# Twelve-head attention: the steps behind it taken into its loop, batch element by batch element, and expert weights loaded in two halves

## The chip, the cores and the metric

The kernel runs on one core of a Trainium2 chip. The metric is the device time of one execution in microseconds (us), and the smaller the better. Engines are named as in the profile: PE is TensorE, DVE is VectorE, ACT is ScalarE, POOL is GpSimd and SP is SyncE, whose queue here only issues DMAs.

## What is computed

The reference is a chain of small transformer parts on four batch elements. A patch tokenizer with two layers of linear attention gives 256 tokens of 192 channels each; 32 text tokens are joined to them (288 tokens). Then follow, each added to the residual `h`: a twelve-head attention with head mixing; a block with a plain twelve-head attention and a mixture of eight experts, two for each token; an attention normalised over a whole batch element; and a mixture of eight experts, one for each token. The change touches the second of these:

```python
h = _layernorm(x, ln1_g, ln1_b)
qkv = h @ qkv_w.T                      # 12 heads of 16
attn = softmax(q @ k^T * scale)
a = attn @ v
a = a @ proj_w.T + proj_b
x = x + a
h2 = _layernorm(x, ln2_g, ln2_b)
logits = h2 @ gate_w.T + gate_b        # 8 experts
top_val, top_idx = top_k(logits, 2)
score = softmax(top_val)
out = sum over e of cw[:, e] * (gelu(h2 @ w1[e].T + b1[e]) @ w2[e].T + b2[e])
return x + out
```

## The kernel before

Every engine has its own hand-written program, and semaphores tie them together. Everything is float32 save the routing masks.

**The twelve-head loop.** A batch element has 288 tokens, in three tiles of 96 rows. The scores are made for 21 tokens and six heads at a time: one matmul gives 126 rows (21 tokens by six heads) by 288 keys. 14 such steps cover the tokens, two groups of heads make 28 steps for a batch element, and four elements 112 steps (`NU`). In step `u` POOL has made the masked queries (`qb`, L1857), up to four steps ahead; PE makes the scores of step `u` (`row_scores`, L669) into one of three banks; DVE takes the row maxima (L1461), ACT the exponential (L1117) into one of four row buffers (`P_rows`); PE transposes the rows of step `u - 2` in three pieces (`turn_rows`, L679); and the turned rows of step `u - 3` are copied into `PT`, by ACT in even and by DVE in odd steps (`keep_rows`, L1099 and L1439). `PT` has three regions of `big`, one for each of the last three groups of heads. Four heads at a time, `outputs` (L695) multiplies the turned weights with the values, in three parts laid on three steps; ACT copies the result (`keep_outputs`, L1107), PE turns it (`turn_outputs`, L706, bank 7), and DVE divides it by the row sums (`divide_outputs`, L1447 and L1448) into `y96`. `output_step(u)` says which of these falls in step `u`: for a batch element the first group of outputs comes in steps 17 to 21, the others in 31 to 40, each counted from its first step, so beside the next element's steps. A loop of 125 steps covers all.

**Behind the loop.** When all is divided, PE turns the attended rows of all four elements (`turn96_of`, L537), ACT copies them into `yT` (L1027), PE projects them (L731), DVE adds each result to `z` (`add_projection`, L1342), which already holds the first norm and the projection's bias (made by POOL ahead of the loop, L1846, `bias_added`). Statistics follow (`ln_stats`, L1211 to L1217), POOL's power -1/2 (`power`, L1789), the normalised rows (`ln_apply`, L1227), PE's transposes (L537) again, ACT's copies with gain and shift (L1029), the gate logits (`logits`, L741), DVE's sum with the bias (L1637), the eight sorted values and their indices (`experts_of_tokens`, L1481 and L1484), and the addition of `z` to the residual `h` (`add_attended`, L1631), half of the tiles at a time. Each matmul group takes the next of eight banks in turn (`claim`). Then comes `route(0)` (L1491 to L1567): one-hots, counts by PE (L768, L769), prefix sums and the slots of the tokens. POOL gathers the tokens of a slot from DRAM (`gather`, L1873), and `mixture(0)` runs the experts, two tiles of 128 slots in each turn of its loop.

**The expert weights.** SP's queue issues the loads in order. `load_w1(0)` (L1952) brings the first weights of all eight experts, 4608 KB in six DMAs, into `big`, where `PT` lay; it waits for the last addition of the projection (L1973). Then come the token stores, when the last norm is done: two of 864 KB, since each token stands twice in `tokens` (L1983). Then the four experts of the second weights that did not fit beside the loop's values (L1986; 579 KB each; the other four are loaded long before). PE waits for all second weights before it turns the first slots, DVE for all first weights before it places the first of them, POOL for the token stores before it gathers.

## Time and profile before

| what | us |
|---|---|
| median of 3 runs | 1041.54 |
| the three runs | 1042.57, 1026.77, 1041.54 |
| the profiled execution's own time | 1031.97 |
| its span in the profile | 1029.9 |
| PE busy in the span | 905.7 |
| DVE busy | 525.5 |
| ACT busy | 425.8 |
| POOL busy | 257.7 |

The span is the time from the first to the last instruction that the profile shows; the execution's own time has 2.1 us around it. Times in rows are counted from the span's start. The twelve-head loop runs from about 532 to 659.5, the part behind it up to the routing to 684, the routing to 702.

### The profile page before, as it was taken

To read this page: it belongs to the slowest core of one execution; us is meant where nothing else is said; L and a number is where in the kernel's file an instruction comes from. 1 tells how busy PE (TensorE), PEld (TensorE's weight loads), DVE (VectorE), ACT (ScalarE), POOL (GpSimd) and SP (SyncE) were. 2 spreads that over 40 slices of the span, in tenths; PEclk is the share of its full clock that TensorE was granted. 3 is DMA by queue.
4 is the path that set the end of the run, shared out by engine and by line. 5 is a ranking of instruction groups with operands and counts; after the bars stand their busy time and mean duration, and the time that the engine had idled before them with its cause. 6 is when DMAs were issued, how large, how long until landed. Compare 5 with 4: busy or idle time off the path is not lost.

```text
span 1029.9 us, 20932 instructions
## 1 busy us (share of the span) xinstructions
PE 905.7 (88%) x7268; PEld 737.8 (72%) x7269; DVE 525.5 (51%) x1674; ACT 425.8 (41%) x1148; POOL 257.7 (25%) x388
## 2 busy tenths in 40 slices
PE   7689899779999999998699999865999948875996
PEld 3359659657888888887576666655999946764995
DVE  0386486574444645445446666585343362365333
ACT  0253563413554544544136656321555413321552
POOL 1100100152332323321313333102444320002431
PEclk9899898979999999999899999956999966986998
DMA  9800000020000000000000000095111175032112
GB/s 355 253 1 1 1 0 1 1 93 1 1 2 2 2 2 2 2 2 2 1 1 2 1 2 2 1 183 187 44 43 42 38 161 101 1 131 113 45 40 85
DMA packets 27996, 50.07 MB, mean 49 GB/s; under 512 B 4476, under 2 KB 21740, under 8 KB 27020
## 3 DMA queue, kind: packets, MB, share of 16 engines
q1 hardware_dynamic: 23756, 40.55, 13.4%
q0 software_dynamic: 4160, 8.46, 2.6%
q8 instruction: 50, 0.82, 0.3%
q14 instruction: 30, 0.25, 0.1%
HBM read 41.13 MB, written 7.86 MB: 48 GB/s over the span
## 4 chain that ended last, share of the span: by engine, by line
PE 78%; DVE 14%; DMA 3%; issue 2%; ACT 2%; POOL 0%; SPq 0%; ACTq 0%; DVEq 0%; POOLq 0%
PE bank L587 11%; PE bank L836 8%; PE bank L596 7%; PE bank L669 6%; PE bank L799 6%; PE bank L605 4%; PE bank L679 3%; PE bank L809 3%; PE bank L555 3%; PE bank L412 3%; PE bank L695 2%; DVE st L1211 2%; PE bank L446 2%; PE bank L472 2%; PE bank L537 2%
## 5 line engine op out<-in xcount | busy, mean ns | idle before, releaser
L587 PE MATMUL bank<-low,qg 96*120 96x288 f32 x464 | 133.4, 410 | 0.5 <-DVE low L1332 0.5
L1789 POOL TENSOR_TENSOR rstd<-ve,mhalf 96x3 f32<-96x3 f32 (+1 forms) x44 | 35.2, 800 | 315.3 <-DVE ve L1217 315.3
L1825 POOL TENSOR_TENSOR qg<-low,wlT 96x240 f32<-96x240 f32 x116 | 68.8, 595 | 161.3 <-PE bank L587 143.8
L1372 DVE TENSOR_REDUCE nm<-bank 120x1 f32<-120x288 f32 x116 | 53.1, 458 | 109.6 <-PE bank L587 108.2
L1048 ACT ACTIVATE pt<-bank,nm 120x288 f32<-120x288 f32 x116 | 58.1, 501 | 108.3 <-DVE nm L1372 107.9
L596 PEld LDWEIGHTS bank<-wms,pt 121*96 121x96 f32 x696 | 84.9, 162 | 16.6 <-issue 0.6
L596 PE MATMUL bank<-wms,pt 121*96 121x120 f32 x696 | 90.1, 265 | 0.4 <-ACT big L1059 0.4
L587 PEld LDWEIGHTS bank<-low,qg 96*120 96x120 f32 x464 | 76.7, 183 | 18.0 <-issue 2.1
L836 PE MATMUL bank<-low,big 128*128 x504 | 87.5, 329 | 0.7 <-ACT big L1134 0.7
L836 PEld LDWEIGHTS bank<-low,big 128*128 128x128 f32 x504 | 81.6, 189 | 3.8 <-issue 3.8
L669 PE MATMUL bank<-low,qg 96*126 96x288 f32 x224 | 75.8, 421 | 0.9 <-DVE low L1332 0.9
L1117 ACT ACTIVATE yT<-bank,nm 126x288 f32<-126x288 f32 x112 | 55.7, 500 | 46.1 <-DVE nm L1461 45.9
L1134 ACT ACT_TABLE_LOAD x21 | 26.9, 1283 | 107.1 <-PE bank L809 107.1
L1461 DVE TENSOR_REDUCE nm<-bank 126x1 f32<-126x288 f32 x112 | 50.4, 453 | 40.0 <-PE bank L669 39.7
L1873 POOL DMA_INDIRECT big<-tokens,slot_row x42 | 46.3, 1102 | 96.8 <-DVE slot_row L1566 45.8
L1574 DVE COPY low<-big 128x1152 f32 x42 | 31.9, 762 | 71.5 <-PE bank L799 68.3
L1134 ACT ACTIVATE big<-bank,low 128x128 f32<-128x128 f32 x252 | 67.9, 397 | 0.9 <-issue 0.3
L799 PE MATMUL bank<-big,low 128*128 128x128 f32 x504 | 67.0, 284 | 0.4 <-DVE big L1588 0.4
L1857 POOL TENSOR_TENSOR qg<-low,hmask 96x126 f32<-96x126 f32 x112 | 43.9, 393 | 92.8 <-PE bank L669 92.6
L799 PEld LDWEIGHTS bank<-big,low 128*128 128x128 f32 x504 | 62.0, 196 | 3.6 <-DVE big L1588 0.8
L1882 POOL DMA_INDIRECT results<-big,slot_row x42 | 41.5, 987 | 70.3 <-DMA results<-big,slot_row 42.7
L679 PEld LDWEIGHTS bank<-ident,yT 126*96 126x96 f32 x336 | 39.5, 126 | 21.4 <-ACT yT L1117 3.9
(242 smaller groups left out, 1676.9 us busy)
## 6 DMA issues: line engine op xcount, KB each, us to landing
low<-in_ew SPq DMA_DIRECT2D x16, 579.0 KB, 7.4
big<-in_patches SPq DMA_DIRECT2D x7, 1024.0 KB, 13.1
big<-in_ew SPq DMA_DIRECT2D x4, 1152.0 KB, 13.6
big<-in_ew SPq DMA_DIRECT2D x4, 768.0 KB, 19.6
tokens<-y SPq DMA_DIRECT2D x3, 864.0 KB, 18.0
z<-results SPq DMA_DIRECT2D x8, 216.0 KB, 4.0
low<-in_qkv_w SPq DMA_DIRECT2D x2, 768.0 KB, 10.5
big<-in_ew SPq DMA_DIRECT2D x4, 384.0 KB, 12.1
```

Source lines behind the costliest of these rows:

```text
L587: mm = pe.matmul(bank[v % 3][0:MR, 0:N], qg[v % 4][0:r, k, :], kT[0:r, k, N * b:N * b + N], start=(k == 0), stop=(k == CK - 1))
L596: mm = pe.matmul(bank[3 + v % 2][0:CP, MR * c:MR * c + MR], pt[v % 4][:, CP * c:CP * c + CP], wms[v % 4][:, :], start=True, stop=True)
L669: pe.matmul(bank[u % 3][0:HC * n, 0:N], qb[u % 4][:, 0:HC * n], kT[0:CP, o, N * b:N * b + N], start=True, stop=True).then_inc(mh_s, 1)
L679: mm = pe.transpose(bank[3 + u % 3][0:CP, HC * n * c:HC * n * (c + 1)], P_rows[u % 4][0:HC * n, CP * c:CP * c + CP], ident[0:HC * n, 0:HC ...
L799: mm = pe.matmul(half[p][q][:, f, :], w1s[p][:, 128 * (HH * q + f):128 * (HH * q + f) + 128], xsT[p][:, 1 - q, :], start=(first and f == 0 ...
L836: mm = pe.matmul(bank[6 + p][:, 0:C], hidS[p][:, f, :], w2all[:, bass.ds(e, 1), C * f:C * f + C], start=(f == 0), stop=(f == FC - 1))
L1048: act.activation(pt[v % 4][0:MR, :], bank[v % 3][0:MR, 0:N], ACT.Exp, bias=nm[v % 4][0:MR, :], accum_out=sums[v % 4][0:MR, :]).then_inc(tk ...
L1117: act.activation(P_rows[u % 4][0:HC * n, :], bank[u % 3][0:HC * n, 0:N], ACT.Exp, bias=nm[u % 4][0:HC * n, :]).then_inc(mh_exp, 1)
L1134: ins = act.activation(hidS[p][:, f, :], bank[2 + 2 * p + q][:, 128 * (f % HH):128 * (f % HH) + 128], func, bias=w2all[:, bass.ds(e, 1), F ...
L1372: dve.tensor_reduce(nm[v % 4][0:MR, :], bank[v % 3][0:MR, 0:N], AX.X, ALU.max, negate=True)\
L1461: dve.tensor_reduce(nm[u % 4][0:HC * n, :], bank[u % 3][0:HC * n, 0:N], AX.X, ALU.max, negate=True).then_inc(mh_max, 1)
L1825: pool.tensor_tensor(qg[u][0:CP, :, :].rearrange("p k (h n) -> p k h n", h=H), qT[0:CP, :, n0:n0 + RT].unsqueeze(2).to_broadcast([CP, CK, ...
```

## The change

The steps behind the loop are laid into it. `BATCH_STEPS` gives, counted from a batch element's first step, where each falls; the elements 0, 1 and 2 are so worked on beside the next element's steps, and element 3 in 17 steps that are added at the end and hold nothing else. Elements 0 to 2 use bank 7 for each of these groups, one after the other; element 3 has a bank for each (`BANK_AT_END`). The turned rows are kept in a buffer for one element (`turned_pair`). POOL's power for the second norm is called ahead of the queries of step 52 of the element. The addition of `z` to `h` is made for each element behind its norm, the last one's in the routing. SP loads the first weights of experts 0 to 3 when the outputs of element 2 are made and those of 4 to 7 when the last outputs are made; the token stores go by batch element. The regions of `PT` are taken in another order, so that the one over experts 0 to 3 is free first. DVE waits for `bias_added` ahead of the loop.

```diff
+BATCH_STEPS = {43: ("turn", 0), 44: ("turn", 1), 46: ("proj", 0), 47: ("proj", 1), 48: ("proj", 2), 51: ("norm", 0),
+               53: ("gain", 0), 54: ("gain", 1), 57: ("gate", 0)}
+BANK_AT_END = {("turn", 0): 0, ("turn", 1): 1, ("proj", 0): 2, ("proj", 1): 3, ("proj", 2): 4, ("gain", 0): 5,
+               ("gain", 1): 0, ("gate", 0): 1}
-W1_LOADS = 6
+W1_LOADS = [12, 6]
+NU_END = NU + BT * CK + 2
...
-              for i in range(3)]
+              for i in (1, 2, 0)]
+        turned_pair = yT[0:CP, N * 6:N * 8].rearrange("p (c n) -> p c n", c=CK)
...
+        def batch_bank(b, stage, i):
+            return bank[7] if b < B - 1 else bank[BANK_AT_END[stage, i]]
...
             def turn_outputs(k):
+                b, G = divmod(k, HG)
                 if k:
                     pe.wait_ge(mh_oT, k)
+                if b and G == 0:
+                    pe.wait_ge(ap_added, NT * b)
+                elif b and G == 1:
+                    pe.wait_ge(al_kept, b)
...
+            def turn_attended(b, c):
+                if c == 0:
+                    pe.wait_ge(mh_oT, HG * b + HG)
+                    if b == B - 1:
+                        pe.wait_ge(mh_exp, NU)
+                elif b < B - 1:
+                    pe.wait_ge(ao_kept, CK * b + c)
+                for i in range(NT):
+                    mm = pe.transpose(batch_bank(b, "turn", c)[0:CP, CP * i:CP * i + CP],
+                                      y96[:, NT * b + i, CP * c:CP * c + CP], ident[0:CP, 0:CP])
+                mm.then_inc(ao_mm, 1)
+            def project_attended(b, i):
+                if i == 0:
+                    pe.wait_ge(ao_kept, CK * b + CK)
+                elif b < B - 1:
+                    pe.wait_ge(ap_added, NT * b + i)
+                for k in range(CK):
+                    mm = pe.matmul(batch_bank(b, "proj", i)[0:CP, 0:C], turned_pair[:, k, CP * i:CP * i + CP],
+                                   wproj96[:, k, :], start=(k == 0), stop=(k == CK - 1))
+                mm.then_inc(ap_mm, 1)
+            def turn_for_gate(b, c):
+                if c == 0:
+                    pe.wait_ge(ln_y, B * POWER[8] + b + 1)
+                    if b < B - 1:
+                        pe.wait_ge(mh_oT, HG * (b + 1) + 1)
+                elif b < B - 1:
+                    pe.wait_ge(ag_kept, CK * b + c)
...
+            def first_logits(b):
+                pe.wait_ge(ag_kept, CK * b + CK)
...
-            for u in range(NU + 13):
+            for u in range(NU_END):
...
+                for b, stage, i in batch_steps(u):
...
+            def keep_attended(b, c):
+                act.wait_ge(ao_mm, CK * b + c + 1)
+                act.activation(turned_pair[:, c, :], batch_bank(b, "turn", c)[0:CP, 0:N], ACT.Copy).then_inc(ao_kept, 1)
+            def keep_for_gate(b, c):
+                act.wait_ge(ag_mm, CK * b + c + 1)
+                act.activation(turned_pair[:, c, :], batch_bank(b, "gain", c)[0:CP, 0:N], ACT.Identity,
+                               scale=vec96[:, 2, c:c + 1], bias=vec96[:, 3, c:c + 1]).then_inc(ag_kept, 1)
...
+            dve.wait_ge(bias_added, 1)
+            for u in range(NU_END):
...
+                for b, stage, i in batch_steps(u):
+                    if stage == "proj":
+                        add_projected(b, i)
+                        if i == NT - 1:
+                            dve.wait_ge(ap_added, NT * b + NT)
+                            ln_stats(z, three(b), CP)
+                    elif stage == "norm":
+                        ln_apply(8, b, z, y96, three(b), CP)
+                        if b < B - 1:
+                            add_attended(b)
+                    elif stage == "gate":
+                        first_experts(b)
...
+                if u - 52 >= 0 and (u - 52) % (CK * BT) == 0:
+                    b8 = (u - 52) // (CK * BT)
+                    power(B * 8 + b8, range(NT * b8, NT * b8 + NT), CP)
...
-                    sp.wait_ge(dve_evac, free_at[("proj", R_P1, B - 1, NT - 1)])
-                    load_w1(0)
-                    sp.wait_ge(ln_y, B * 8 + B)
+                    for b in range(B):
+                        if b == B - 2:
+                            sp.wait_ge(mh_o, HG * (B - 1))
+                            load_w1(0, 0, EX // 2)
+                        elif b == B - 1:
+                            sp.wait_ge(mh_o, HG * B)
+                            load_w1(0, EX // 2, EX)
+                        sp.wait_ge(ln_y, B * 8 + b + 1)
+                        for c in range(CHOICES[0]):
+                            r0 = T * c + N * b
+                            sp.dma_start(tokens[0][r0:r0 + N, :].rearrange("(t p) c -> p t c", p=CP),
+                                         y96[:, NT * b:NT * b + NT, :]).then_inc(tokens_out[0], 16)
+                    load_w2(0, [e for e in range(EX) if e not in past_values])
```

`add_projected`, `first_experts` and `add_attended` are the old operations for one element, with the new semaphores.

## Rows read from the trace of the kernel before

**Rows 1.** Busy time of each engine in 15 us of the loop; then clock, DMA share.
```profile
core 0: us, PE busy (x) PEld busy (x) DVE busy (x) ACT busy (x) POOL busy (x), PEclk, DMA share, GB/s
575.00:590.00 15.00, 15.00 (x104) 10.20 (x103) 10.35 (x26) 10.04 (x23) 5.85 (x16) 1.00 0.00 1
```

**Rows 2.** Timeline (start, length) of bare steps of the loop.
```profile
588.20 0.39 POOL L1857 TENSOR_TENSOR qg<-low,hmask 96x126 f32<-96x126 f32 x1 [0.41 <-PE bank L669]
588.27 0.65 PE L669 MATMUL bank<-low,qg 96*90 96x288 f32 x2
...
588.96 0.45 DVE L1461 TENSOR_REDUCE nm<-bank 90x1 f32<-90x288 f32 x1 [0.35 <-PE bank L669]
...
589.09 0.65 PE L669 MATMUL bank<-low,qg 96*126 96x288 f32 x2
589.34 0.54 DVE L1439 COPY big<-bank 96x378 f32<-96x378 f32 x1
...
589.79 0.44 DVE L1461 TENSOR_REDUCE nm<-bank 126x1 f32<-126x288 f32 x1
```

**Rows 3.** Chain that ended last (start, length), one step of two batch elements.
```profile
576.54 0.52 PE bank L669 x2
...
607.64 0.52 PE bank L669 x2
```

**Rows 4.** Timeline of VectorE, a division and the copy behind it.
```profile
567.40 0.23 DVE L1447 RECIPROCAL o_rec<-bank 96x12 f32<-96x12 f32 x1 [0.20 <-PE bank L706]
...
567.94 0.54 DVE L1439 COPY big<-bank 96x378 f32<-96x378 f32 x1
```

**Rows 5.** Chain that ended last, from the loop's end to the first gather.
```profile
659.57 2.19 PE bank L537 x24
661.75 1.97 PE bank L731 x12
...
664.13 0.89 DVE st L1211 x3
...
665.55 0.79 DVE z L1342 x3
...
673.99 0.87 DVE y L1227 x3
...
674.90 1.20 PE bank L537 x6
...
678.90 1.79 PE bank L741 x12
...
681.87 1.35 DVE h L1631
...
684.23 0.17 DVE s L1644
...
702.53 4.91 DMA big<-tokens,slot_row
```

**Rows 6.** Timeline behind the loop, GpSimd's power and ScalarE's copies with gain.
```profile
665.63 0.85 POOL L1789 TENSOR_TENSOR rstd<-ve,mhalf 96x3 f32<-96x3 f32 x1 [17.49 <-DVE ve L1217]
...
678.46 1.07 ACT L1029 ACTIVATE yT<-bank,vec 96x288 f32<-96x288 f32 x2 [1.73 <-PE bank L537]
```

**Rows 7.** Busy time by stretch behind the loop, columns as in rows 1.
```profile
657.00:661.00 4.00, 2.67 (x34) 1.85 (x25) 0.58 (x2) 1.35 (x5) 0.00 (x0) 1.00 0.00 0
673.00:675.00 2.00, 0.98 (x7) 0.88 (x7) 1.78 (x9) 0.36 (x1) 0.91 (x1) 0.50 0.66 161
```

**Rows 8.** Timeline, SP's issue of first weights and token stores.
```profile
672.57 7.24 SPq L1958 DMA_DIRECT2D big<-in_ew  x6
...
679.85 11.47 SPq L1984 DMA_DIRECT2D tokens<-y  x2
```

**Rows 9.** Stretches of the DMA engines (us, clock, DMA share, GB/s).
```profile
676.00:680.00 4.00, 0.50 1.08 240
...
704.00:707.50 3.50, 0.50 0.68 273
```

**Rows 10.** DMA issues of the page: the gathers, KB each left out, us to landing.
```profile
big<-tokens,slot_row POOLq DMA_INDIRECT x42, 2.7
```

More of the change, by code:

```diff
@@ L708, in turn_outputs @@
                 mm.then_inc(mh_e, 1)
-            for u in range(NU + 13):
+            def turn_attended(b, c):
[25 more added lines that the diff above has]
+                    pe.wait_ge(ag_kept, CK * b + c)
+                for i in range(NT):
+                    mm = pe.transpose(batch_bank(b, "gain", c)[0:CP, CP * i:CP * i + CP],
+                                      y96[:, NT * b + i, CP * c:CP * c + CP], ident[0:CP, 0:CP])
+                mm.then_inc(ag_mm, 1)
+            def first_logits(b):
+                pe.wait_ge(ag_kept, CK * b + CK)
+                for i in range(NT):
+                    for k in range(CK):
+                        mm = pe.matmul(batch_bank(b, "gate", 0)[0:CP, EX * i:EX * i + EX],
+                                       turned_pair[:, k, CP * i:CP * i + CP], gate_w[0][:, k, :],
+                                       start=(k == 0), stop=(k == CK - 1))
+                mm.then_inc(al_mm, 1)
+            for u in range(NU_END):
                 if u < NU:
@@ L720, in _ @@
                         turn_outputs(k)
[L722 to L733 removed]
+                for b, stage, i in batch_steps(u):
+                    if stage == "turn":
+                        turn_attended(b, i)
+                    elif stage == "proj":
+                        project_attended(b, i)
+                    elif stage == "gain":
+                        turn_for_gate(b, i)
+                    elif stage == "gate":
+                        first_logits(b)
+            pe.wait_ge(al_kept, B)
             def logits(s, n, b):
@@ L859, in mixture @@
                                    start=True, stop=True), "dve")
-            for b in range(B):
-                pe.wait_ge(ln_y, B * POWER[8] + b + 1)
-                turn96_of(8, b)
-                if b:
-                    logits(0, 8, b - 1)
-            logits(0, 8, B - 1)
             mixture(0)
@@ L1451, in divide_outputs, with experts_of_tokens, add_attended, add_projected @@
                     .then_inc(mh_oT, 1)
-            for u in range(NU + 13):
+            def experts_of_tokens(tiles):
+                for t in tiles:
+                    ins = dve.max(top[:, t, :], lg[:, t, :])
+                link(ins)
+                for t in tiles:
+                    ins = dve.max_index(topi[:, t, :], top[:, t, :], lg[:, t, :])
+                link(ins)
+            def add_attended(b):
+                dve.tensor_tensor(h[:, NT * b:NT * b + NT, :], h[:, NT * b:NT * b + NT, :], z[:, NT * b:NT * b + NT, :],
+                                  ALU.add)
+            def add_projected(b, i):
+                t = NT * b + i
+                dve.wait_ge(ap_mm, t + 1)
+                dve.tensor_tensor(z[:, t, :], z[:, t, :], batch_bank(b, "proj", i)[0:CP, 0:C], ALU.add)\
+                    .then_inc(ap_added, 1)
+            def first_experts(b):
+                dve.wait_ge(al_mm, b + 1)
+                dve.tensor_tensor(lg[:, NT * b:NT * b + NT, :],
+                                  batch_bank(b, "gate", 0)[0:CP, 0:NT * EX].rearrange("p (t e) -> p t e", t=NT),
+                                  row[0:CP, R_GB:R_GB + EX].unsqueeze(1).to_broadcast([CP, NT, EX]),
+                                  ALU.add).then_inc(al_kept, 1)
+                dve.wait_ge(al_kept, b + 1)
+                experts_of_tokens(three(b))
+            dve.wait_ge(bias_added, 1)
+            for u in range(NU_END):
                 if 3 <= u < NU + 3 and (u - 3) % 2:
@@ L1499, in route @@
                 if s == 0:
-                    add_attended(range(TT // 2, TT))
+                    add_attended(B - 1)
                 ps = take(("count", s))
@@ L1894, in mixture @@
                     scatter(n + 1)
-            for b in range(B):
+            for b in range((NU - 52 + CK * BT - 1) // (CK * BT), B):
                 power(B * 8 + b, range(NT * b, NT * b + NT), CP)
```

81 lines of the change are left out of this document (26 added, 55 removed).

## The prediction

> **What bounds the kernel now.** I read the page first, then busy time by stretch, then the steps of the twelve-head loop one by one, and last the chain that ended last over the stretch that the change takes apart.
>
> In the loop TensorE is the bound: in a stretch of 15 us it is busy for 15.00, VectorE for 10.35, ScalarE for 10.04, GpSimd for 5.85, at a granted clock of 1.00 [rows 1]. The timeline of single steps says the same without trusting busy time: a bare step (scores, three transposes) begins 0.81 us after the one before (588.27 to 589.09), again and again [rows 2]. A step with output matmuls takes twice that, and a batch element of 28 steps 31.1 us (576.54 to 607.64, the same step of two elements [rows 3]). VectorE works back to back at 0.38 us for a row maximum and 0.45 for a copy of transposed rows [rows 2], and a copy falls to it in every second step: 0.6 us of each 0.81. So it has about 0.2 us to spare in a bare step, and no more.
>
> After the loop comes a serial part. The last division ends at 659.5; then the attended rows are turned, projected, normalised, turned again and gated, four batch elements one behind the other, and the routing begins at 684.23 [rows 5]: 24.7 us. The chain of waits lies on TensorE first and then on VectorE, whose statistics, additions and norms of four elements follow each other.
>
> Meanwhile the DMA engines fill up. The expert weights are issued from 672.57 and the token stores from 679.85 (their issue alone takes 11.47 us [rows 8]); the rest of the second weights follows them. From 676 to 704 the DMA engines are full (seven windows of 4 us, share 1.05 to 1.09; the first stands here), and they run dry between 704 and 707.5, share 0.68 [rows 9]. The first gather, issued at 702.53, therefore needs 4.91 us until TensorE goes on [rows 5], where the median gather lands in 2.7 [rows 10].
>
> **The tail, what goes.** In the new order only the last batch element is left when the loop ends. Its chain from 659.5: six transposes and two copies by ScalarE, until about 660.8; six projection matmuls with their additions, 2.6 us as from 661.5 to 664.13, so 663.4; statistics 1.42 (664.13 to 665.55) [rows 5]; GpSimd's power 0.85 [rows 6] and hand-overs, 665.85; norm 0.87 [rows 5], 666.75; the first half of the transposes with hand-over 0.8 (half of 1.20 [rows 5] and 0.2), the two copies with gain 1.07 [rows 6], so 668.7; twelve passes of gate logits 1.79; sum with bias, top values and indices 1.0 (683.22, the end of the addition, to 684.23) [rows 5] with hand-over, 671.8. That is 12.4 us before 684.23. If TensorE has fallen to 1.2 GHz for all of it, projection and transposes cost some 2.2 more; if it holds 2.4 GHz the logits cost 1 less: 10.2 to 13.4.
>
> The routing itself (684.23 to 702.53) is a VectorE chain that keeps its length. What changes is the queue of transfers. Before, 4608 KB of first weights, 1728 KB of tokens and 2316 KB of second weights had to pass in 34 us. Now half of the first weights goes in the last quarter of the loop and the token stores of three elements earlier. Left behind the loop are 2304 + 432 + 2316 = 5052 KB, at the same rate 20 us. SP may issue the second half when the last outputs are made, some 1.7 before the last division ends (657.8), the last element's tokens at 666.8 (a quarter of the data: 2.9 us of issue at most), then the second weights from 669.7; all 5052 KB end near 678 by the rate, near 680 where the last 2316 KB (9 us) queue behind their issue. The gather now comes at 690.1, so 10 us of cover lie over that load; without it the old wait returns, at most 2.4 us. With an empty queue I take the median 2.7 for the 4.91: 2.2 us; bounds 0 and 2.4. Tail together: 12.4 + 2.2 = 14.6 us less (bounds 10.2 and 15.8).
>
> **The loop, what comes.** Nothing can hide work on an engine that is full, so I charge TensorE's part whole. Per batch element, at the loop's clock: six transposes 0.55 (24 in 2.19), six projection matmuls 1.97, six transposes 0.55 [rows 5], logits. These show only at 1.2 GHz, 1.79 [rows 5]; half of that, 0.9, is the floor; I take 1.1. Together 4.2 us, for three elements 12.5 (11.9 to 14.6).
>
> Then the queues of the others. VectorE executes in order, and TensorE can turn rows of step u only when their maximum and exponential of step u are done, two steps after the scores. I walk the steps that carry the work of one element, from the end of the third projection matmul (P, in step 48). VectorE: hand-over 0.2, addition 0.36 and statistics 1.42 [rows 5], six row maxima of steps 49 to 54 at 0.38, three copies at 0.45 [rows 2], a division 0.54 (567.40 to 567.94 [rows 4]), the norm 0.87, the residual addition that moved here (half of the 1.35 us [rows 5], 0.68). The maximum of step 54 is written at about P + 7.8. TensorE alone would ask for it at P + 5.8. On the way it waits for the maximum of 49 (held by the statistics; 0.6), of 50 (0.5), and of 52 (held by norm and residual; 0.8), and at the end it waits once more: both gain transposes use bank 7, and the second waits for ScalarE's copy of the first (0.53, half of 1.07 [rows 6]), which is queued behind a rows copy and an exponential, 1.0. Sum 2.9 us. GpSimd's power stands ahead of the queries of step 52 and waits for the statistics: P + 2.0 + 0.85 + 0.39 [rows 2, 6] = P + 3.25, just under the P + 3.4 at which TensorE asks: no cost. The same one-bank wait in steps 43 and 44 is 0.2, and the logits' max and index on VectorE ahead of a rows copy cost the outputs of step 59 another 0.2. So 3.3 us of waits on 4.2 of work: 7.5 for each of the elements 0 and 1. The work of element 2 ends in step 113, when the rows are running out; its logits, bias sum and indices stand ahead of the last rows copy, which the last outputs need: 1.1 + 0.2 + 1.0 less the old hand-over: 2.1 us. Element 2 costs 0.75 + 1.97 + 0.55 + 2.9 + 2.1 = 8.3. Loop: 7.5 + 7.5 + 8.3 = 23.3 us more. Bounds of the waits: nothing, or everything inserted on VectorE (5.2) and ScalarE (2.1) showing in full, 7.3 an element, 22 in all.
>
> Edits at nothing: the early load is 2304 KB in a stretch where the DMA engines idle (share 0.00 [rows 1]) and nothing waits for it; VectorE's wait for the bias before the loop, because GpSimd makes the first queries after the bias in its own order; the rotated row buffers; the routing's smaller residual addition, as VectorE waited for TensorE's counts there.
>
> **Sum.** 23.3 - 14.6 = 8.7 us slower. The profiled execution took 1031.97 (span 1029.9, 2.1 around it): 1040.7. The runs shown have their median 9.6 above it: 1050.2. Runs of one kernel lie 16 us apart (1026.77 to 1042.57), so I forecast the middle of the two, 1045.5. A change under about 2% (20.8 us) is not to be told from none here.
>
> **Rivals.** *The waits stay away.* VectorE's lumps fit the two steps of slack, and only TensorE's work is paid: 12.5 - 14.6 = 2 us faster, 1030 to 1039. For it: over the whole loop VectorE is busy only two thirds. Against it: the lumps lie in bare steps, with 0.2 us of room each.
>
> *The added work hides on TensorE.* Small matmuls slip between the big ones, the loop stays as long, and the 14.6 us are won: 1017 to 1027, not slower at all. For it speaks only that weight loads fill 10.20 of 15 us [rows 1]; against it the even beat of 0.81 us. The Trainium skill ("Perfetto Trace Analysis", Identifying the Most-Contended Engine) says that matmul busy time is no good measure of TensorE's nearness to its limit and that weight load share is; by that there would be a third of room. The beat of the steps, measured start to start, decides for me.
>
> *The clock falls in the loop.* The new waits thin TensorE's work in steps 43 to 57 so far that it is granted 1.2 GHz there. These steps hold 15 beats, three outputs, a turn and the 4.2 us, some 19 us of TensorE time; at half clock 16 more per element beyond the waits, 48 for three: 1089 on the profile. It decides for slower by over 2% once 12 us more than forecast are lost. For it: after the thin stretch at the tail the clock is 0.50 at 673 to 675, TensorE busy for 49% [rows 7]. Against it: from 657 to 661 TensorE is busy 67% and holds 1.00 [rows 7], and in my walk it works 5.8 of 8.7 us, the same 67%. The Trainium skill ("TensorE: Matmul & The Clock Gate", A second HAM failure mode: psum-queue depth-cycling) describes a kernel in which short idles between groups, from cycling through PSUM banks, made the clock swing; bank 7 passed to and fro is such a pattern. No row here shows it at this density.
>
> *The early load does nothing*, because the gather is slow for itself: 2.2 us less won, inside the range.
>
> **Chances.** Forecast (net +3 to +16) 0.60, waits stay away 0.18, work hides 0.07, clock falls 0.10, larger waits than walked 0.05. The range adds the spread of the runs: from 1029 (waits stay away on a low run) to 1064 (waits near their bound on a high run). Slower by over 2%: the clock and a little of the large waits, 0.12. Faster by over 2% would need more than the whole tail gain, only the spread of runs could show it: 0.03. Within 2%: 0.85.
>
> **What would show it.** A batch element in the loop takes 38.6 us in place of 31.1, with idle TensorE ahead of the row transposes in the four or five steps after the third projection, released by ScalarE, and one wait of about 1 us ahead of the second gain transposes. From the last division to the routing 12.3 us; DMA idle before the gather; the first transposes of the experts 2.7 us behind the gather. Wrong would be: 35 us per element (no waits), 31 (work hidden), or a granted clock under 1.00 within the loop.

## The result, and the profile after

The changed kernel takes 1044.89 us in the median of four executions (1043.03 to 1048.95), the kernel before 1034.15 in the same comparison (1026.58 to 1042.57): a ratio of 1.0126, with an interval from 1.008 to 1.0173. So it is slower by about 1.3%. The whole interval lies above 1, so this is slower and not merely noise, though it stays under the 2% that the prediction took as the least that can be told. Profiled, it took 1043.03 (span 1041.2) where the kernel before took 1031.97 (span 1029.9): 11.3 us of span to be found.

First the loop. The chain of waits shows the first projection matmuls of elements 0, 1 and 2, which stand at the same step of each; the columns are start, length and what.

```profile
580.61 0.82 PE bank L755 x4
...
619.00 0.82 PE bank L755 x4
...
659.05 0.82 PE bank L755 x4
```

The starts lie 38.39 and 40.05 us apart, where the same step of two elements lay 31.1 apart before [rows 3]. Busy time by stretch, columns as in [rows 1]:

```profile
575.00:590.00 15.00, 14.44 (x99) 9.64 (x97) 9.71 (x30) 7.79 (x19) 4.96 (x12) 1.00 0.00 1
590.00:605.00 15.00, 13.36 (x101) 9.06 (x100) 9.45 (x30) 8.73 (x20) 4.67 (x11) 1.00 0.11 31
```

TensorE, busy for 15.00 of 15 before, is busy for 13.36 in the second stretch: work has been added, and gaps too. Where they come from is seen in the timeline of VectorE behind the third projection matmul of element 0, which starts at 584.33. The columns are start, length, engine, line, operation, tiles and count; in brackets stands the idle time and who ended it.

```profile
585.57 0.88 DVE L1284 BATCH_NORM_STATS2 st<-z 96x6 f32<-96x192 f32 x3
...
586.82 0.17 DVE L1290 TENSOR_SCALAR ve<-mv 96x3 f32<-96x3 f32 x1
586.90 0.46 DVE L1563 TENSOR_REDUCE nm<-bank 126x1 f32<-126x288 f32 x1
...
588.99 1.17 DVE L1300 TENSOR_SCALAR y<-z,mv,rstd 96x192 f32<-96x192 f32 x3
590.08 0.74 DVE L1536 TENSOR_TENSOR h<-h,z 96x576 f32<-96x576 f32 x1
590.75 0.54 DVE L1512 COPY big<-bank 96x378 f32<-96x378 f32 x1
591.21 0.80 DVE L1563 TENSOR_REDUCE nm<-bank 126x1 f32<-126x288 f32 x2
```

Read them against a beat of 0.81 us [rows 2]. The statistics hold the queue for 1.3 us, and the row maximum (L1563) comes at 586.90. Norm and residual addition hold it again, from 588.99 to 590.75, and two maxima then come back to back at 591.21. ScalarE's exponential needs the maximum, and TensorE's transposes need the exponential:

```profile
592.23 0.53 PE L701 MATMUL bank<-ident,yT 126*96 126x126 f32 x3 [0.84 <-ACT yT L1187]
592.83 0.59 ACT L1176 ACTIVATE yT<-bank,vec 96x288 f32<-96x288 f32 x1
593.47 0.45 PE L767 MATMUL bank<-ident,y 96*96 96x96 f32 x3 [0.71 <-ACT yT L1176]
```

TensorE idles 0.84 us for the exponential (L1187), then 0.71 for the copy of the first gain transposes (L1176), which has to leave bank 7 before the second ones may go there. These end at 593.76, by the start of the next scores: P + 8.78, with P at 584.98. The walk had said P + 8.7.

Element 1 lost 1.66 us more than element 0. The first window below holds the gap of element 0, the second the gap of element 1, 38.39 us later, and the rest what followed it:

```profile
591.61:593.61 2.00, 0.67 (x5) 0.42 (x6) 1.22 (x4) 1.93 (x5) 0.26 (x1) 1.00 0.54 159
...
630.00:632.00 2.00, 0.67 (x5) 0.42 (x6) 1.22 (x4) 1.93 (x5) 0.25 (x1) 1.00 0.52 153
632.00:634.00 2.00, 2.00 (x11) 1.38 (x11) 0.95 (x2) 1.66 (x4) 0.40 (x1) 0.73 0.00 0
634.00:636.00 2.00, 2.00 (x9) 1.57 (x8) 0.66 (x2) 0.89 (x2) 0.55 (x2) 0.50 0.00 0
636.00:638.00 2.00, 2.00 (x19) 1.83 (x18) 0.87 (x7) 0.50 (x1) 0.30 (x2) 0.92 0.00 0
```

The waits leave TensorE 0.67 of 2 us busy, and behind that the granted clock (the column before the DMA share) is 0.73 and then 0.50, TensorE's lower level of 1.2 GHz, before it comes back. TensorE is busy for 2.00 of 2 all the while and does only 9 matmuls from 634 to 636, against 19 in the next window. But the gap alone does not decide it: element 0 had the same gap, with the same counts of instructions and also 0.67 of 2 us busy, and its clock stayed at 1.00.

Then the end of the loop, the tail and the gather, again from the chain of waits:

```profile
677.03 2.94 PE bank L717 x24
...
681.40 3.00 PE bank L717 x24
...
687.43 4.11 PE bank L755 x12
...
691.96 0.89 DVE st L1284 x3
...
697.21 2.10 PE bank L775 x12
...
718.81 1.12 POOL big L1958
...
720.24 2.77 DMA big<-tokens,slot_row
...
730.83 3.91 PE bank L903 x24
```

The clock has fallen once more, before the two last output groups: 2.94 and 3.00 us for 24 matmuls, against 1.70 and 1.64 before. It is back at 1.00 from 685 to 687 and falls again with the projection (4.11 us against 1.97 before [rows 5]; the logits, 2.10 against 1.79, were slow already).

The chain must be read with care at the gather. Before, its 4.91 us start at the issue of the first gather (702.53) [rows 5]; after, its 2.77 us start at the issue of the second (720.24). The timelines show both gathers, first before, then after:

```profile
707.58 0.45 PE L789 MATMUL bank<-ident,big 128*128 128x128 f32 x1 [6.84 <-DMA big<-tokens,slot_row]
```

```profile
721.61 0.45 PE L856 MATMUL bank<-ident,big 128*128 128x128 f32 x1 [4.59 <-DMA big<-tokens,slot_row]
...
723.05 0.48 PE L856 MATMUL bank<-ident,big 128*128 128x128 f32 x1 [0.78 <-DMA big<-tokens,slot_row]
```

From the issue of the first gather (702.53 before, 718.81 after) to TensorE's first transpose of what it brought it was 5.05 us and is 2.80. But TensorE then waits for the second, issued 1.43 us behind the first, and the first-layer matmuls start 4.72 us behind the first issue (723.53), before 6.53 (709.06): 1.8 us sooner.

The account, between the same places of both traces, in us (the "before" distances are read in the trace of before from the same chain; "forecast" is the prediction's term):

```
stretch                                        before   after   change  forecast
start of the span to the first outputs         547.02   546.40   -0.6     0
first outputs to outputs of step 59             45.35    52.63   +7.3    +7.5
one element further                             31.10    40.06   +9.0    +7.5
from there to the last division                 35.43    46.42  +11.0    +8.3
last division to the routing                    25.33    14.92  -10.4   -12.4
routing to the first gather                     18.30    18.38   +0.1     0
first gather to the second layer's matmuls      13.81    12.02   -1.8    -2.2
from there to the end                          313.56   310.37   -3.2     0
sum                                           1029.9   1041.2   +11.3    +8.7
```

The loop costs 3.9 more than forecast, the tail gives back 2.0 less, the gather 0.4 less. In the last line but one the two kernels run the same instructions, and differ in where their granted clock changes; those 3.2 us were not forecast, and no run isolates their cause. In the window that lies 140 to 150 us behind the start of the second layer's matmuls the clock is 0.50 before and 0.78 after.

### The profile page after: what moved, and what is told of

The parts are those of the page before. It is cut to its first block, busy times and chain, and to the rows that moved or that the text cites. A ratio compares the mean times of both kernels' runs of the same rounds, so it can differ in the third digit from the quotient of the medians.

```text
span 1041.2 us, 20936 instructions
## 1 busy us (share of the span) xinstructions
PE 910.5 (87%) x7268; PEld 735.6 (71%) x7269; DVE 526.1 (51%) x1676; ACT 425.8 (41%) x1148; POOL 257.6 (25%) x388
## 4 chain that ended last, share of the span: by engine, by line
PE 76%; DVE 14%; issue 3%; DMA 3%; ACT 3%; POOL 0%; SPq 0%; ACTq 0%; DVEq 0%; POOLq 0%
PE bank L609 11%; PE bank L903 8%; PE bank L618 7%; PE bank L866 6%; PE bank L691 4%; PE bank L627 4%; PE bank L577 3%; PE bank L876 3%; PE bank L701 3%; PE bank L717 2%; PE bank L434 2%; DVE st L1284 2%; PE bank L494 2%; PE bank L468 2%; PE bank L532 2%
## 5 line engine op out<-in xcount | busy, mean ns | idle before, releaser
L1187 ACT ACTIVATE yT<-bank,nm 126x288 f32<-126x288 f32 x112 | 55.8, 500 | 62.9 <-DVE nm L1563 62.8
L1563 DVE TENSOR_REDUCE nm<-bank 126x1 f32<-126x288 f32 x112 | 49.8, 451 | 38.6 <-PE bank L691 38.1
L701 PE MATMUL bank<-ident,yT 126*96 126x126 f32 x336 | 54.9, 272 | 4.5 <-ACT yT L1187 4.1
```

Of the source, the lines that this page charges most:

```text
L701: mm = pe.transpose(bank[3 + u % 3][0:CP, HC * n * c:HC * n * (c + 1)], P_rows[u % 4][0:HC * n, CP * c:CP * c + CP], ident[0:HC * n, 0:HC ...
L1187: act.activation(P_rows[u % 4][0:HC * n, :], bank[u % 3][0:HC * n, 0:N], ACT.Exp, bias=nm[u % 4][0:HC * n, :]).then_inc(mh_exp, 1)
L1563: dve.tensor_reduce(nm[u % 4][0:HC * n, :], bank[u % 3][0:HC * n, 0:N], AX.X, ALU.max, negate=True).then_inc(mh_max, 1)
```

## The experiments

All are compared with the kernel before, run on the same chip: its medians were 1030.75, 1030.93 and 1032.39 us in the three comparisons. Where a run is set beside the changed kernel's 1044.89, that is across two comparisons, and loose by some us more. Where the loop begins differs by up to 10 us between executions (first outputs at 544.4 to 556.0), so whole times are loose by some us. The distance between elements repeats to 0.02: this is the number to read.

**VectorE's lumps taken out.** What the loop costs beyond TensorE's own work should be VectorE's queue. For the elements 0 to 2 this kernel leaves out the statistics, two of the three norm tiles and the residual addition, so its results are not those of the reference, and it takes the top values and indices behind the last rows.

```diff
-                            ln_stats(z, three(b), CP)
+                            if b == B - 1: ln_stats(z, three(b), CP)
+                            else: dve.tensor_scalar(ve[...], mv[...], EPS, None, ALU.add).then_inc(ln_var, 1)
-                        ln_apply(8, b, z, y96, three(b), CP)
-                        if b < B - 1:
-                            add_attended(b)
+                        ln_apply(8, b, z, y96, three(b) if b == B - 1 else [NT * b], CP)
+                if u in (NU + 4, NU + 5, NU + 9):
+                    experts_of_tokens(three((NU + 4, NU + 5, NU + 9).index(u)))
```

> Leaves out, for elements 0 to 2: the statistics of the second norm, two of its three tiles and the residual addition; their top values and indices are taken behind the last rows. TensorE's and ScalarE's work stays whole. My theory (the waits come from VectorE's queue): the same place of two elements in the loop (the first projection matmuls, 38.4 us apart in the changed kernel) lies 35.3 to 36.2 apart, the idle time of the row transposes released by the exponential falls under 0.5 us in all, and the last division ends 8 to 10 us earlier than 686.1. Rival (the added time is TensorE's own work and its clock): still 38 us apart.

It took 1031.08 us, one execution. The chain of waits, then TensorE's busy time over one element, in the kernel before and in this one:

```profile
580.70 0.82 PE bank L755 x4
...
616.52 0.82 PE bank L755 x4
...
652.34 0.82 PE bank L755 x4
```

```profile
576.54:607.64 31.10, 31.10 (x223) 20.18 (x222) 19.85 (x49) 19.61 (x46) 11.00 (x29) 1.00 0.00 1
```

```profile
580.70:616.52 35.82, 35.47 (x259) 24.05 (x258) 21.54 (x54) 21.56 (x51) 11.76 (x29) 1.00 0.05 13
```

35.82 apart, 4.7 more than before: TensorE is busy 4.4 us longer (forecast 4.2) and idle for 0.35. What TensorE still waits for, from 575 to 672 (us in total, times, longest; first this kernel, then the changed one):

```profile
PE bank L767 <- ACT yT L1176: 0.9, 3, 0.3
...
PE bank L701 <- ACT yT L1187: 0.4, 1, 0.4
```

```profile
PE bank L701 <- ACT yT L1187: 3.5, 6, 0.8
PE bank L767 <- ACT yT L1176: 2.1, 3, 0.7
```

The wait for the exponentials goes from 3.5 to 0.4 us, though ScalarE's own instructions are unchanged, so it was VectorE's maxima that came late. TensorE's added work is paid in full. The clock holds 1.00 in the loop, and the last division comes 10.6 us earlier than in the changed kernel's profile, a little more than the 8 to 10 expected. Behind the last rows the clock falls again, but later: the first of the two last output groups takes 1.70 us and only the second 3.08.

**Two banks.** The second transposes of each pair go to bank 6, so that they need not wait for ScalarE's copy of the first.

```diff
-            return bank[7] if b < B - 1 else bank[BANK_AT_END[stage, i]]
+            if b < B - 1:
+                return bank[6] if stage in ("turn", "gain") and i == 1 else bank[7]
+            return bank[BANK_AT_END[stage, i]]
```

> The second transposes of each pair go to bank 6, which is idle there, for elements 0 to 2. My theory (the one-bank wait costs 0.2 at the first pair and 0.7 to 1.0 at the second): elements 37.2 to 37.7 apart in place of 38.4, the whole 2.5 to 3.5 us shorter. Rival (the wait only moves to the next row transposes, since VectorE and ScalarE are the bound in these steps): under 0.3 us per element, nothing in the time.

1037.42 us, ratio 1.0072 (1.0047 to 1.0097). The elements lie 37.52 and 37.52 apart:

```profile
582.44 0.82 PE bank L757 x4
...
619.96 0.82 PE bank L757 x4
...
657.48 0.82 PE bank L757 x4
```

The wait for the copy is gone from the list of TensorE's waits, and 0.87 us an element with it. The longer wait, for the exponentials, stays:

```profile
PE bank L703 <- ACT yT L1187: 4.2, 7, 0.8
```

No window of 2 us within these elements has a clock under 1.00. The whole time lies 7.5 us under the changed kernel's 1044.89, where 2.5 to 3.5 were expected; 0.87 an element and the missing fall of the clock, 1.66, are read in the trace, the rest is not traced.

**Work put off.** The residual additions, the top values and the indices of the elements 0 to 2 are made behind the last rows, where VectorE waits for TensorE.

```diff
+                if u in (NU + 4, NU + 5, NU + 9):
+                    b = (NU + 4, NU + 5, NU + 9).index(u)
+                    add_attended(b)
+                    experts_of_tokens(three(b))
```

> The residual additions and the top values and indices of elements 0 to 2 are moved behind the last rows, where VectorE idles. My theory (VectorE's queue is what TensorE waits for): 0.74 us less in front of the maximum of step 52 and 0.9 less in front of a copy in step 58, so elements 37.4 to 37.8 apart, and the last outputs 1 us earlier on top; whole 2.5 to 4 us shorter. Rival (a lump in front of one maximum is absorbed by slack): no change.

1040.29 us, ratio 1.01 (1.0058 to 1.0142), elements 37.56 and 37.57 apart: 0.82 saved each. The walk charged 0.8 to the norm and the residual addition together and 0.2 to the indices. The whole is 4.6 us under the changed kernel, where 2.5 to 4 were expected. The clock holds through the loop here too, with one bank.

**Statistics spread.** Each projection's tile gets its statistics as soon as it is added, in place of three behind the third.

```diff
-                        if i == NT - 1:
-                            dve.wait_ge(ap_added, NT * b + NT)
-                            ln_stats(z, three(b), CP)
+                        dve.wait_ge(ap_added, t + 1)
+                        ins = dve.bn_stats(st[0:CP, t, :], z[:, t, :])
```

> The changed kernel with one edit: the statistics of a tile are taken right behind its projection, so that two of three fall in steps with output matmuls, where VectorE has slack. My theory: the lump ahead of the maximum of step 49 is 0.6 us shorter, elements 37.7 to 38.0 apart in place of 38.4. Rival: 38.4 as before, since the later lumps set the pace alone.

One execution, 1049.63 us. The second distance is 37.86, inside what was expected, the first 39.54, outside. The windows over the latter show the clock again, in the same place of the element as before, behind a thin stretch:

```profile
594.00:598.00 4.00, 2.82 (x17) 1.73 (x16) 3.86 (x10) 2.31 (x7) 1.85 (x5) 1.00 0.39 111
598.00:602.00 4.00, 3.50 (x14) 2.60 (x15) 1.46 (x3) 2.37 (x6) 0.79 (x2) 0.62 0.02 4
```

The difference, 1.68, is what a fall costs everywhere: the changed kernel 1.66, and the kernels with the load late and with fillers, below, 1.66 to 1.70. The distance without a fall is then 38.4 in the changed kernel and 40.1 with one.

**All three cures.** Two banks, work put off and statistics spread together; the rival was that the clock behind the last rows falls because of the waits within the loop.

> As the last one without any filler. My theory: elements 36.2 us apart; without fillers the clock falls behind the loop as in the changed kernel, so the whole is 7 to 9 us shorter than the changed kernel and ratio to before 1.002 to 1.007. Rival (without waits in the loop the clock would hold behind it too): last two output groups 1.7 us each without fillers, ratio under 1.000.

1038.70 us, ratio 1.0048 (1.0014 to 1.0082), as expected, though 6.2 us under the changed kernel and not 7 to 9; elements 36.18 and 36.16 apart, as expected from the single savings (38.4 less 0.9, 0.8 and 0.5). So some 0.7 us of wait is left over TensorE's 4.4. Behind the last rows the clock still falls, so the rival is out as it was stated. But it falls one output group later than in the changed kernel, as it did with the lumps out: the first group takes 1.70 us here in place of 2.94, and only the second is slow:

```profile
677.99 1.70 PE bank L721 x24
...
681.12 3.08 PE bank L721 x24
```

```profile
678.00:684.00 6.00, 5.39 (x51) 2.21 (x51) 4.57 (x32) 0.41 (x1) 0.00 (x0) 0.65 0.02 4
```

**The early load alone.** The kernel before, its own order of work kept, with the first weights in two halves, the second when the last outputs are made, and the row buffers rotated as in the change.

```diff
-                    sp.wait_ge(dve_evac, free_at[("proj", R_P1, B - 1, NT - 1)])
-                    load_w1(0)
+                    sp.wait_ge(mh_o, HG * (B - 1))
+                    load_w1(0, 0, EX // 2)
+                    sp.wait_ge(mh_o, HG * B)
+                    load_w1(0, EX // 2, EX)
```

> The kernel before with the load alone: half of the first weights when the outputs of element 2 are made, half when the last outputs are made; token stores whole as before. My theory: loop unchanged (31.1 us an element), DMA engines idle before the first gather, gather to the experts' second-layer matmuls 1.8 us shorter, the whole 1.5 to 2.5 us faster than before. Rival (the load disturbs the loop or the gather is slow for itself): no gain, or elements over 31.2 us apart.

1024.79 us, ratio 0.9952 (0.9929 to 0.9975): faster than before by half a per cent. Its loop is as before, its routing begins at 684.17 (before 684.23), and the transfers are over before the gather:

```profile
690.00:696.00 6.00, 1.06 (x4) 0.47 (x2) 5.52 (x18) 0.47 (x2) 0.00 (x0) 0.50 0.04 15
```

```profile
703.93 2.72 DMA big<-tokens,slot_row
...
713.63 4.02 PE bank L836 x24
```

The 2.72 us are again those of the second gather. From the issue of the first (702.50) it is 11.13 us to the second layer's matmuls, before 13.81. That is 2.7 us, where 1.8 was expected: the first-layer matmuls start 1.9 us sooner behind the issue (4.67 for 6.53), and the rest is that they run faster, 24 of them in 2.33 us for 2.86, with the clock coming back sooner (0.93 from 710 to 712, where before it is 0.55 from 712 to 714). The whole is 6.0 us faster by the medians of ten and seventeen executions, where 1.5 to 2.5 was expected. The span of the profiled one is 6.6 shorter: the other 3.9 comes later, in stretches with the same instructions. There the clock is 1.00 in the window 140 to 150 us behind the start of the second layer's matmuls, before 0.50. Why it comes back at another time there, no run shows; so of the gain, 2.7 us are traced to the gather and what follows it, and the larger part is measured without a cause.

**The load whole and late.** The changed kernel with all first weights issued when the last outputs are made.

```diff
-                        if b == B - 2:
-                            sp.wait_ge(mh_o, HG * (B - 1))
-                            load_w1(0, 0, EX // 2)
-                        elif b == B - 1:
+                        if b == B - 1:
                             sp.wait_ge(mh_o, HG * B)
-                            load_w1(0, EX // 2, EX)
+                            load_w1(0, 0, EX)
```

> The changed kernel with all first weights loaded when the last outputs are made. My theory: with 4608 + 432 + 2316 KB behind the loop at some 250 GB/s the DMA engines are busy for 29 us from 684.4, to about 714, still ahead of the gather at 718.8, so the gather keeps its 2.8 us and the second-layer matmuls of the experts stay 12.0 us behind it: the early half is worth nothing in the changed order, and the gain of the load is that it starts 14 us sooner. Rival (the early half is what frees the queue): the gather is back at 4.5 us or more and the second-layer matmuls come 13.5 us or more behind it.

1044.75 us, one execution; the gather is issued at 720.50 and the second layer's matmuls start at 732.44, 11.94 behind it, as with the early half (12.02). The transfers now end near 716, some 11 us later than in the changed kernel (near 705), and still ahead of the gather (columns as in [rows 9]):

```profile
710.00:714.00 4.00, 0.50 1.04 422
714.00:718.00 4.00, 0.50 0.45 183
718.00:722.00 4.00, 0.50 0.00 0
```

So in the new order it is the start at the last outputs that frees the gather, and the half loaded in the loop's last quarter gains nothing.

**Fillers for the clock.** Matmuls of the identity into a free bank, meant to keep TensorE busy behind the last rows (54) and in the routing (96). TensorE also waits for ScalarE's last copy of rows ahead of the first of them.

```diff
+            def fill(i, n):
+                for _ in range(n):
+                    pe.matmul(bank[i][:, 0:128], ident[:, :], ident[:, :], start=True, stop=True)
...
+                if u in FILL:
+                    fill(5, FILL[u])
```

> The changed kernel with matmuls of the identity into a free bank where TensorE waits, from the last rows to the first experts (54 before the routing, 96 in it); nothing reads them. My theory (behind the loop TensorE was granted 1.2 GHz, and it costs 2.7 us on the two last output groups, 2.1 on the projection, some 2 on transposes and logits, 3 on the first experts): granted clock 0.95 or more from 676 to 720, the two last output groups 1.7 us each in place of 3.0, the whole 6 to 10 us shorter. Rival (the clock costs nothing there, VectorE and ScalarE set the chain, or the fillers stand in the way of the work behind them): within 2 us of the changed kernel, or slower.

1049.83 us, ratio 1.0162 (1.0132 to 1.0192): missed. The chain of waits shows both sides:

```profile
678.99 1.59 PE bank L722 x24
...
688.21 1.95 PE bank L760 x12
...
706.19 15.88 PE bank L689 x128
...
722.70 7.23 PE bank L689 x64
```

The clock holds: 1.59 us for outputs that took 2.94 and 3.00, 1.95 for the projection in place of 4.11. But one filler counts as two passes of some 0.11 to 0.12 us, and 64 of them (128 passes, 15.88 us) stand behind the counts and ahead of the matmuls that give the tokens' slots. Those start 22.8 us behind the start of the routing (699.24 to 722.08), in the changed kernel 15.4 us. The clock also fell in both elements of the loop here, 40.06 and 40.10 apart.

The same fillers were put into the kernel with the three cures,

> The changed kernel with four edits together: second bank, residual additions and indices behind the last rows, each tile's statistics right behind its projection, and the fillers. My theory: the three first edits take 1 + 0.8 + 0.5 us off an element, so elements lie 36.0 to 36.8 us apart (31.1 + 4.2 of work + little waiting), and with the fillers the whole is 12 to 18 us shorter than the changed kernel, level with the one before (ratio 0.99 to 1.00), not clearly below it, because TensorE's 4.2 us per element stay. Rival (the waits are the whole cost): faster than before by 1% or more.

which took 1036.43 us, ratio 1.0053 (1.0033 to 1.0073): elements 36.17 and 36.18 apart as expected, the whole 8.5 us under the changed kernel and not 12 to 18, and the ratio above the 0.99 to 1.00 that was expected. And into the kernel with the early load alone:

> The kernel before with the early load and with fillers behind the loop (10 ahead of each of the last three norms' transposes, 16 after the logits, 96 in the routing). My theory: granted clock near 1.00 from 672 to 716; transposes and logits 2 to 3 us shorter, the first experts 2 to 3 us; with the 2.7 us of the load 6 to 9 us faster than before, a version that beats both. Rival (fillers delay the real work or the clock costs nothing here): level with the early load alone.

1031.91 us, ratio 1.0002 (0.9984 to 1.0021): missed for the same reason: 128 passes of fillers take 14.29 us ahead of the slots, and from the last division to the second layer's matmuls it is 60.6 us, 54.8 with the early load alone.

Then half as many (27 behind the rows, 34 and 16 in the routing), with the three cures:

> The changed kernel with second bank, residual additions and indices behind the last rows, statistics behind each projection, and half of the fillers. My theory: second-layer matmuls at 717 to 719 in place of 725, the whole 6 to 8 us shorter than with all fillers, ratio to before 0.995 to 1.002; still slower than the kernel before with early load and fillers, by the 4.2 us of TensorE work per element less what the tail saves. Rival (the waits and the clock were the whole cost of the change): faster than that one.

1033.49 us, ratio 0.9989 (0.9959 to 1.0019), elements 36.17 and 36.16 apart. From the last division to the routing it is 11.3 us, in place of 14.92, at full clock:

```profile
678.00:684.00 6.00, 5.93 (x55) 4.83 (x48) 2.99 (x16) 1.11 (x3) 0.00 (x0) 1.00 0.57 146
```

This is the change with most of its avoidable costs removed, and it is level with the kernel before. It is 2.9 us under the one with all fillers, where 6 to 8 were expected. With the early load alone and few fillers:

> The kernel before with the early load and about half of the fillers (4 ahead of each of the last three norms' transposes, 6 after the logits, 34 and 16 in the routing): each filler took 0.22 us, so the fuller version kept TensorE busy 5 us past the moment the counts and the slots were ready, and these must now fit the waits. My theory: clock 1.00 to the first experts, second-layer matmuls near 710 in place of 716.3 before and 713.6 with the load alone; the whole 5 to 8 us faster than before, 2 to 4 faster than the load alone: the version that beats both. Rival (what the clock gives back is off the chain): level with the load alone, ratio 0.995.

1025.61 us, ratio 0.9945 (0.9908 to 0.9982), against 0.9952 without fillers: expected were 2 to 4 us more than the load alone gives, and the fillers add nothing that can be measured. From its last division to the second layer's matmuls are 55.0 us, 54.8 without fillers. These two beat the kernel before, by half a per cent, and the changed one, and the simpler of them is the early load alone.

## Why the prediction was right or wrong

**The sign and the size.** Forecast was +8.7 us on the profiled execution, measured +11.3 (+14.5 before the second layer's matmuls, 5.8 more than forecast, from where identical code gave back 3.2). The time of 1045.5 us stands 0.6 from the median of 1044.89, by luck: the kernel before came out at 1034.15, not at the 1036.8 that the middle between profile and median implies, and the 3.2 us given back stood in no term. The prediction also held that a change under about 2% is not to be told from none; with an interval of 1.008 to 1.0173 this change of 1.3% is told.

**TensorE's work is paid in full: right.** With VectorE's lumps out an element costs 35.82, of which 31.10 were there, and TensorE is busy for 35.47 of it. The rival that the work hides, and 31 us an element with it, is out. The Trainium skill ("Perfetto Trace Analysis", Identifying the Most-Contended Engine) judges TensorE's room by the share of weight loads and by MFU, the share of its peak rate that is used. Weight loads filled 10.20 of 15 us before [rows 1] and fill 9.64 after, beside 14.44 for matmuls, and 4.7 us per element still came on top: here the measurement goes with the beat of the steps, and against the third of room that the weight loads alone would leave.

**The waits: right in kind and size.** 38.39 less 31.1 and 4.2 is 3.1 us per element, forecast 3.3 (2.9 if the work is taken at its measured 4.4). The places are those of the walk, P + 8.7 against 8.78, and three edits took 0.9 (the bank handed over), 0.8 (residual addition and indices) and 0.5 (statistics) away. "Waits stay away" is out.

**The clock in the loop: the step that failed.** The prediction took it that "from 657 to 661 TensorE is busy 67% and holds 1.00" and so charged nothing for it in the loop. In the trace after, TensorE is busy for 6.73 of the 8.78 us of the walk, more than that, but the waits bunch at its end, 630 to 632 is busy for only 0.67 of 2 us, and the clock fell once, for about 4 us and 1.66 us of time. The rival had it fall in every element and for all of 19 us, 48 us in all; it falls in some elements only and comes back soon. It fell in four kernels in the loop (the changed one, with the late load, with fillers, with spread statistics), in five of the eight elements that lie between two first projections there, and in none of the twelve such elements of the six that use two banks, put work off or leave lumps out. So shorter waits keep it up. What decides between two elements with the same gap, as 0 and 1 of the changed kernel, stays open. The Trainium skill ("TensorE: Matmul & The Clock Gate", A second HAM failure mode: psum-queue depth-cycling) tells of clock swings from idles that cycling through banks makes. The trace agrees in that the fall follows such an idle (0.71 us ahead of the second gain transposes), and in that two banks keep it away; but the same idle in element 0 was followed by no fall, and putting VectorE's work off keeps the clock up with one bank as well, so the bank is one cause of the idle among two.

**Behind the last rows: a term too small.** Element 2 cost 11.0 where 8.3 was forecast, since the two last output groups ran at half clock, 2.94 and 3.00 us, before 1.70 and 1.64: 2.6 us. The prediction charged nothing for the clock here either, and this is the larger part of that step's failure. Together with element 1 this is the 3.9 by which the loop missed. What makes the clock fall there is settled only in part. With most waits of the loop gone, in two kernels, it still fell, but one output group later (1.70 and 3.08 us): there about half of the cost went with the waits. With work put off alone both groups stayed slow (3.14 and 3.08). From 668 to 677 TensorE is busy for 5.33 of 9 us at 1.00, with 1.82 us idle ahead of the outputs for VectorE's last copy of rows, and then it falls; before, from 650 to 660, it was busy for 7.06 of 10 and did not fall. Fillers between the last rows and outputs keep it up.

**The tail: right, and sized at the optimistic clock.** Forecast 12.4 less with bounds 10.2 to 13.4, measured 10.4. The projection took 4.11 instead of 1.97, which is the 2 us. The lower bound had said just this, "if TensorE has fallen to 1.2 GHz for all of it".

**The gather: right, for half the reason given.** 1.8 less, forecast 2.2. From the first gather's issue to TensorE it is 2.80 us, forecast 2.7, where it was 5.05: this step gives the 2.2. The 0.4 is lost to a wait that was in no term: TensorE then stands for the second gather, issued 1.43 us behind the first, which the full transfers had hidden. But the half load in the last quarter had no part in it: with the whole load at the last outputs the distance is the same. The prediction counted 10 us of cover over 5052 KB; the 2304 KB more fit into it. The token stores' issue was charged at up to 2.9 us and took 0.83, and so was no part of it.

**Why it is not faster.** The change moves three quarters of a serial part of 24.7 us beside an engine that is full. The serial part had TensorE waiting for VectorE, in the loop TensorE is paid in full: some 13 us of its work, 9 of waits and 4 of clock against 12.2 won. Even without most of the avoidable waits and at full clock it comes out level with before.

## What to carry to other kernels

Before serial work is laid into a loop, ask for the loop's full engine and for the slack of each in-order queue per step: the work on the full engine is paid in full, and a lump longer than the slack is a wait, though that queue is two thirds busy over the loop. Split the lumps, put off what nobody waits for, and hand two banks to and fro in place of one. Try the parts of a change alone: here the small part about the transfers gained 0.5% by itself, and both parts together cost 1.3%.

## What the runs showed of the hardware

A thin stretch can cost twice, for itself and for the clock behind it: TensorE was busy 0.67 of 2 us, then at 1.2 GHz for about 4 us while fully busy, 1.66 to 1.70 us each time in four kernels. It need not: the same stretch one element earlier, also 0.67 of 2 us, left the clock at 1.00. A 128x128 f32 identity matmul went as two passes, 20 passes in 2.33 us, 128 in 14.29 and in 15.88, 0.22 to 0.25 us a filler, and 150 of them cost more than the clock gave. The issue of the two whole token stores took SP 11.47 us behind loads that kept the DMA engines full [rows 8], and 2.34 us with the early load alone, where the engines were nearly idle (share 0.07 from 675 to 676). In the changed kernel a quarter of the data took 0.83 us, at 668.52 and at 695.31 alike, though the share is 0.28 around the first and 0.63 around the second.
